# Two graph layers on one core: x loaded over all partitions, VectorE's first steps reordered, two more gathers in halves, the last V product moved

**Profiler page.** One profiled execution on the slowest core, in us unless ns is written; L12 is line 12 of the kernel. 1 busy time (PEld: TensorE's weight loads), 2 busy tenths in 40 slices (PEclk: granted clock), 3 DMA queues, 4 the chain that ended last, 5 costly groups with the idle time before them and its releaser, 6 DMA issues.

```text
span 1180.2 us, 19333 instructions
## 1 busy us (share of the span) xinstructions
PE 1089.3 (92%) x6929; PEld 704.4 (60%) x6929; DVE 893.1 (76%) x1492; ACT 507.8 (43%) x740; POOL 402.1 (34%) x329
## 2 busy tenths in 40 slices
PE   0569998999999999989999999999999999999988
PEld 0446686454454554456666666666666666666676
DVE  7989999999971107887787787787787787787763
ACT  1701312122122232065465465465465555555477
POOL 0700240222311200044344344444444434434456
PEclk9989999999999999999999999999999999999999
DMA  9443454453522101110020020010011011010010
GB/s 213 134 125 90 130 140 125 125 155 95 141 56 54 54 1 49 41 46 27 19 63 25 22 62 19 25 55 25 27 49 31 27 44 36 27 57 26 9 37 19
DMA packets 77131, 73.92 MB, mean 63 GB/s; under 512 B 4881, under 2 KB 71698, under 8 KB 77074
## 3 DMA queue, kind: packets, MB, share of 16 engines
q1 hardware_dynamic: 77074, 73.16, 22.9%
HBM read 47.98 MB, written 8.39 MB: 48 GB/s over the span
## 4 chain that ended last, share of the span: by engine, by line
PE 70%; DVE 17%; issue 5%; ACT 5%; POOL 2%; DMA 0%; DVEq 0%; ACTq 0%; POOLq 0%
PE banks L1143 23%; PE banks L687 11%; PE banks L1155 9%; PE banks L1159 9%; PE banks L1157 9%; DVE small L447 6%; PE banks L700 4%; PE banks L710 2%; ACT small L1077 2%; DVE big L476 2%; PE banks L733 1%; DVE adj_pair L458 1%; PE banks L1127 1%; DVE small L454 1%; POOL rows_a L382 1%
## 5 line engine op out<-in xcount | busy, mean ns | idle before, releaser
L912 POOL TENSOR_TENSOR small<-small 128x512 f16<-128x512 f32 x256 | 300.7, 1176 | 376.2 <-ACT small L1083 371.0
L1143 PE MATMUL banks<-small,h2t 128*128 128x512 f16 x1536 | 368.9, 380 | 10.2 <-ACT small L1067 4.7
L1077 ACT ACTIVATE small<-small,exp_bias,exp_scale 128x512 f32<-128x512 f32 x256 | 207.4, 810 | 267.8 <-DVE small L987 267.8
L687 PE MATMUL banks<-big 128*128 128x256 fp8e3 (+1 forms) x1408 | 241.3, 330 | 58.4 <-DVE big L476 58.4
L1155 PE MATMUL banks<-v_hi,small 128*128 128x257 f16 x1024 | 279.9, 273 | 3.7 <-ACT rows_b L1091 2.5
L1159 PE MATMUL banks<-v_hi,small 128*128 128x257 f16 x1024 | 279.5, 273 | 0.0
L1157 PE MATMUL banks<-v_lo,small 128*128 128x256 f16 x1024 | 279.1, 273 | 0.0
L953 DVE SCALAR_TENSOR_TENSOR big<-adj_pair,banks 128x512 f32<-128x512 uint8 x256 | 175.4, 686 | 122.8 <-PE banks L1143 120.6
L1143 PEld LDWEIGHTS banks<-small,h2t 128*128 128x128 f16 x1536 | 148.4, 98 | 155.6 <-DVE big L953 11.6
L687 PEld LDWEIGHTS banks<-big 128*128 128x128 f16 x1408 | 135.7, 97 | 157.4 <-issue 48.7
L987 DVE TENSOR_TENSOR small<-big,banks 128x512 f32<-128x512 f32 x256 | 173.0, 680 | 27.7 <-PE banks L1174 14.1
(11 more groups left out here) (112 smaller groups left out, 678.8 us busy)
## 6 DMA issues: line engine op xcount, KB each, us to landing
adj_pair<-in_adj SPq DMA_DIRECT2D x64, 256.0 KB, 2.8
adj_pair<-in_adj SPq DMA_DIRECT2D x22, 512.0 KB, 3.7
small<-adj_pair SPq DMA_DIRECT2D x88, 128.0 KB, 3.5
small<-in_adj SPq DMA_DIRECT2D x10, 512.0 KB, 3.7
small<-small SPq DMA_DIRECT2D x40, 128.0 KB, 3.5
h2t<-in_x SPq DMA_DIRECT2D x8, 512.0 KB, 10.5
rows_a<-in_x SPq DMA_DIRECT2D x8, 512.0 KB, 5.0
x_scratch<-rows_b SPq DMA_DIRECT2D x8, 512.0 KB, 3.9
```

The source lines that it names most:

```text
L687: last = nc.tensor.matmul(res_ps[c % 2][:, h, q], h_j[:, k, s, h * P:(h + 1) * P], chosen, start=(k == 0 and s == 0), stop=(k == KT - 1 an ...
L912: nc.gpsimd.tensor_tensor(p_lo[:, slot, :], p_32[:, slot, :], p_hi[:, slot, :], ALU.subtract)\
L1077: nc.scalar.activation(p_32[:, slot, :], p_32[:, slot, :], ACT.Exp, bias=exp_bias[:, :], scale=exp_scale[:, :])\
L1143: last = nc.tensor.matmul(qk_ps[turn(k) % QK_RING], h2t[:, h, s, k * P:(k + 1) * P], t_q[:, h, u, :], start=(n == 0), stop=(n == 5))
```

**Timings so far.**

| before | |
|---|---|
| median of 3 runs | 1183.23 us (1181.19 to 1183.37) |
| the profiled execution, its own time | 1181.98 us |
| its span in the trace | 1180.2 us |
| TensorE busy with matmuls | 1089.3 us, 92% |
| VectorE busy | 893.1 us, 76% |
| ScalarE busy | 507.8 us, 43% |
| GpSimd busy | 402.1 us, 34% |
| chain of work that ended last | TensorE 70%, VectorE 17%, ScalarE 5%, issue 5% |
| largest lines of that chain | scores 23%, gather 11%, values 27%, scan 6% |
| mean granted TensorE clock | 0.991 |

**Task.**

```python
# layer 0: the mean over the first 16 neighbours of each row, then an MLP
h = jnp.maximum(_layernorm(x, axis=-1), 0.0)
_, idx = jax.lax.top_k(adj.astype(jnp.float32), 16)
hidden = h + jnp.sum(h[idx], axis=1) / 16
x = x + jax.nn.relu(hidden @ W1 + b1) @ W2 + b2
# layer 1: attention under the mask, 4096 x 4096 scores
h = jnp.maximum(_layernorm(x, axis=-1), 0.0)
q, k, v = h @ Wq.T, h @ Wk.T, h @ Wv.T
scores = jnp.where(adj.T, q @ k.T, -1e30)
attn = jnp.where(adj.T, jax.nn.softmax(scores, axis=1), 0.0)
x = x + attn @ v
```

**Patch.** x is loaded by eight transfers that each cover all 128 partitions, in place of eight that each cover 32. VectorE's order from tile 2 to tile 5 is scan 2, scan 3, select 2, select 3, scan 4, the maxima of the weights, turns 2 and 3, select 4. On TensorE the weight products stand in the middle of the first gather, the transpose of the weight maxima stands ahead of the second half of chunk 0, and the scale broadcast stands at its end, ahead of the first MLP product. Chunks 3 and 4 are gathered in halves; the transposes of h2 in chunk 1 stand at k = 26 and 29; the second layer norm of chunk 4 stands behind tile 26. In layer 1 the last V product stands between the transpose and the spread of the first maxima, and its high and low parts inside the first chunk of values.

```diff
--- before.py
+++ after.py
@@ -47,9 +47,10 @@
 MASK_UNIT = 2.0 ** -6
 EPS = 1e-5
 TR_H2_AT = [20, 24]
+FIRST_TR_H2_AT = [26, 29]
 EARLY = 2
-HALVED = (0, 1, 2)
-LN2_BEHIND = {8: 0, 12: 1, 17: 2, 22: 3, 27: 4, 31: 5, 32: 6}
+HALVED = (0, 1, 2, 3, 4)
+LN2_BEHIND = {8: 0, 12: 1, 17: 2, 22: 3, 26: 4, 31: 5, 32: 6}
 H_SCALE = 2048.0
 P_SCALE = 16384.0
 NEG = -1.0e30
@@ -95,8 +96,7 @@
 
         @block.gpsimd
         def _(pool):
-            pool0(pool)
-            pool1(pool)
+            pool1(pool, pool0(pool))
 
         @block.vector
         def _(dve):
@@ -292,11 +292,10 @@
 
         def load_x(half):
 
-            for g in range(GR):
-                sp.dma_start(x_all[32 * g:32 * (g + 1), HK * half:HK * (half + 1), :]
-                             .rearrange("p (w b) m -> p w (b m)", b=4),
-                             x[g * GW + half * HW * P:g * GW + (half + 1) * HW * P, :]
-                             .rearrange("(w r b) m -> r w (b m)", r=32, b=4)).then_inc(x_loaded[half], 16)
+            for w in range(HW * half, HW * (half + 1)):
+                sp.dma_start(x_all[:, 4 * w:4 * (w + 1), :].rearrange("p b m -> p (b m)"),
+                             x.rearrange("(g w r b) m -> w g r (b m)", g=GR, w=NW, r=32)[w])\
+                    .then_inc(x_loaded[half], 16)
 
         def load_rows(c):
             if c > 0:
@@ -398,7 +397,7 @@
             ln2_low(c - 1)
             v_low(c - 1)
         ln2_low(NC - 1)
-        v_low(NC - 1)
+        return lambda: v_low(NC - 1)
 
 
     def vector(dve):
@@ -540,7 +539,7 @@
 
         def ln1_half(half):
             ln1.begin(half)
-            dve.wait_ge(x_loaded[half], 16 * GR)
+            dve.wait_ge(x_loaded[half], 16 * (NW // 2))
             last = row_stats(x_all[:, HK * half:HK * (half + 1), :], ln1_sets[half][0], range(HK))
             row_var(last, ln1, ln_ready, ln1_sets[half], HK)
             row_scale(ln1, std1_done, half + 1, ln1_sets[half]).then_inc(h_scaled, 1)
@@ -559,12 +558,19 @@
         turn(1)
         extend(2)
         scan(2)
+        extend(3)
+        scan(3)
         select(2)
-        extend(3)
-        for n in range(3, TILES + 1):
+        select(3)
+        extend(4)
+        scan(4)
+        setup_max()
+        turn(2)
+        turn(3)
+        extend(5)
+        select(4)
+        for n in range(5, TILES + 1):
             tile(n)
-            if n == 4:
-                setup_max()
             if n == 5:
                 setup_scale()
             if n == 6:
@@ -647,9 +653,9 @@
         act.wait_ge(w_loaded, 64)
 
         mlp_in(0)
-        mlp_relu(0)
         act.wait_ge(bc_done, 1)
         nc.scalar.activation(a_abs[:, 2:4], m_ps[:, P:P + 2], ACT.Copy).then_inc(bc_copied, 1)
+        mlp_relu(0)
         for c in range(1, NC):
             ln2_std(c - 1)
             ln2_rows(c - 1)
@@ -664,11 +670,8 @@
             mlp_relu(NC - 1)
             v_high(NC - 2)
 
-        def last_v():
-            copy_v(NC - 1)
-            v_high(NC - 1)
-
-        return last_relu, (lambda: ln2_std(NC - 1)), (lambda: ln2_rows(NC - 1)), (lambda: copy_h2t(NC - 1)), last_v
+        return last_relu, (lambda: ln2_std(NC - 1)), (lambda: ln2_rows(NC - 1)), (lambda: copy_h2t(NC - 1)), \
+            (lambda: copy_v(NC - 1)), (lambda: v_high(NC - 1))
 
 
     def tensor(pe):
@@ -756,21 +759,23 @@
             for tiles in ((0, 2), (2, TC)) if halves else ((0, TC),):
                 for k in range(0 if tiles[0] else first, KT):
                     gather_tile(c, k, tiles)
-                    if c > 0 and tiles[1] == TC and k in TR_H2_AT:
-                        transpose_h2(c - 1, [TR_H2_AT.index(k)])
+                    at = FIRST_TR_H2_AT if c == 1 else TR_H2_AT
+                    if c > 0 and tiles[1] == TC and k in at:
+                        transpose_h2(c - 1, [at.index(k)])
 
         pe.wait_ge(shared_consts, 4)
         for k in range(KT):
             gather_tile(0, k, (0, 2))
-        weights_1()
+            if k == HK - 1:
+                weights_1()
+        pe.wait_ge(max_ready, 2)
+        nc.tensor.transpose(m_ps[0:2, 0:P], a_abs[:, 0:2], ident[:, :]).then_inc(row_done, 1)
         for k in range(KT):
             gather_tile(0, k, (2, TC))
-            if k == 28:
-                pe.wait_ge(max_ready, 2)
-                nc.tensor.transpose(m_ps[0:2, 0:P], a_abs[:, 0:2], ident[:, :]).then_inc(row_done, 1)
+            if k == KT - 1:
+                pe.wait_ge(scale_ready, 1)
+                nc.tensor.matmul(m_ps[:, P:P + 2], ones[0:2, :], sc[:, 4:6], start=True, stop=True).then_inc(bc_done, 1)
         mlp_up(0)
-        pe.wait_ge(scale_ready, 1)
-        nc.tensor.matmul(m_ps[:, P:P + 2], ones[0:2, :], sc[:, 4:6], start=True, stop=True).then_inc(bc_done, 1)
         pe.wait_ge(bc_copied, 1)
         mlp_down(0)
         for c in range(1, NC):
@@ -786,7 +791,7 @@
             pe.wait_ge(h2_copied, DH * NC)
 
         return (lambda: mlp_up(NC - 1)), (lambda: mlp_down(NC - 1)), (lambda: transpose_h2(NC - 1)), h2_there, \
-            (lambda: v_product(NC - 1)), (lambda: pe.wait_ge(v_lo_done, NC))
+            (lambda: v_product(NC - 1)), (lambda: pe.wait_ge(v_copied, NC)), (lambda: pe.wait_ge(v_lo_done, NC))
 
     return sync, pool, vector, scalar, tensor
 
@@ -900,7 +905,7 @@
                 .then_inc(out_stored, 16)
         sp.wait_ge(out_stored, 16 * (NC - 1) + 16 * TC)
 
-    def pool(pool):
+    def pool(pool, last_v_low):
         nc.gpsimd.memset(exp_bias[:, :], math.log(P_SCALE)).then_inc(bias_set, 1)
 
         def low(c, k):
@@ -914,6 +919,8 @@
 
         for k in range(KT):
             low(0, k)
+            if k == 6:
+                last_v_low()
         with pool.Fori(1, NC) as c:
             for k in range(KT):
                 low(c, k)
@@ -1096,10 +1103,12 @@
                 exps(c, k)
                 if not first and k == 0:
                     rows_scaled(c - 1)
+                if first and k == 4:
+                    v_high()
                 if more2 and k - 1 in T_AT:
                     round_t(c + 2, T_AT.index(k - 1))
 
-        mlp_relu, ln2_std, ln2_rows, copy_h2t, v_high = finish
+        mlp_relu, ln2_std, ln2_rows, copy_h2t, copy_v, v_high = finish
         round_t(0, 0)
         mlp_relu()
         round_t(0, 1)
@@ -1108,7 +1117,7 @@
         round_t(1, 1)
         ln2_rows()
         copy_h2t()
-        v_high()
+        copy_v()
         act.wait_ge(bias_set, 1)
         chunk(0, first=True)
         with act.Fori(1, NC - 2) as c:
@@ -1184,13 +1193,15 @@
                 if k >= LAG:
                     values(c, k - LAG)
             for k in range(KT - LAG, KT):
+                if first and k == KT - TC:
+                    v_there()
                 if more and k == KT - LAG + 1:
                     transpose_max(c + 1)
                 if more and k == KT - LAG + 3:
                     spread_max(c + 1)
                 values(c, k)
 
-        mlp_up, mlp_down, transpose_h2, h2_there, v_product, v_there = finish
+        mlp_up, mlp_down, transpose_h2, h2_there, v_product, v_read, v_there = finish
         t_product(0, 0)
         mlp_up()
         t_product(0, 1)
@@ -1198,7 +1209,6 @@
         for k in range(KT):
             if k == KT - TC:
                 h2_there()
-                v_product()
             scores(0, k)
             if k in T_AT:
                 t_product(1, T_AT.index(k))
@@ -1206,9 +1216,10 @@
                 transpose_h2()
         scores(1, 0)
         transpose_max(0)
+        v_product()
+        spread_max(0)
         scores(1, 1)
-        spread_max(0)
-        v_there()
+        v_read()
         chunk(0, first=True)
         with pe.Fori(1, NC - 2) as c:
             chunk(c)
```

**Effect.** Slower: a run takes 0.97% more time than it did.

| | before | after |
|---|---|---|
| median | 1181.19 us (1179.02 to 1183.37, 5 runs) | 1192.74 us (1192.01 to 1196.45, 5 runs) |
| ratio after / before | | 1.0097, 95% interval 1.0076 to 1.0117 |
| the profiled execution, its own time | 1181.98 us | 1192.61 us |
| its span in the trace | 1180.2 us | 1190.7 us |

What follows compares the result with a forecast made beforehand. TensorE was taken to set the pace from about 74 us, almost without a gap. Gains and costs of 3.5 + 3.3 + 6.2 - 0.5 + 1.0 = 13.5 us led from 1183.2 to about 1170 us, range 1163.5 to 1177.

Steps and rivals of the forecast that it cites:

- The new x transfers bring nothing.: At the start: no gain from the new loading of x, since the second square root still stands behind ScalarE's first-half rows.
- Tile 3, for which the second half of the first gather waits, about 3.5 us earlier: First gather: two scans run beside GpSimd's h subtractions, so less of tile 2's selection is slowed; tile 3 about 3.5 us earlier.
- VectorE's lead: After the first gather: VectorE some 7 us ahead, as scale steps no longer wait at its end; closes the 3.3 us wait.
- The waits of 3.3 us for a tile and of 6.2 us for GpSimd's low part of h2 close.: TensorE's tile wait at about 199 us (3.3 us) and three h2 waits, chunks 1, 4 and 5 (6.2 us in all), go.
- Halves cost 0.5 us.: Gathering in halves: half products take 0.114 us each against 0.228 us for full ones; 0.5 us charged.
- The last V product moved: 1 us.: First maxima of layer 1: removes a 2.32 us VectorE gap but holds up the spreading, so about 1 us gained.
- The way to slower that was named: Half products at 0.1275 us cost 3.5 us in each of two chunks, waits only move: about 1186 us; chance slower 0.04.

**Why the prediction was wrong.**

The prediction was 1170 us; the kernel took 1192.74 us, against 1181.19 us before. The main cause is the new way of loading x: each of its transfers kept only four of the 16 DMA engines at work, so x came late and TensorE began 23.8 us late (67.42 against 43.63 us). The step of the prediction that failed is the one that put the cost of these transfers at nothing, and it decides the sign.

- **"The new x transfers bring nothing."** It was half right. A quicker arrival of x gains nothing: in a variant whose transfers also cover all 128 partitions, but read 512 rows that lie in a run, x landed early (6.0 us in place of 10.5 us in the median), and TensorE's first product still began at 43.85 us, since the square root of the second half stands behind ScalarE's rows of the first. But the transfers of the change do not land early. The prediction gave a reason why they could gain nothing, and none why they would cost nothing. **They are the main cause of the loss: put alone into the kernel before, they cost 22.9 us (1204.93 against 1182.05 us); with the old transfers put back, the change takes 1169.53 us, 12.5 us less than the kernel before (1182.05 us in the same runs).** The trace shows the mechanism: the source of each transfer is four blocks of rows, 1 MB apart, and the DMA share fell from about 1 to 0.26, 4.2 of 16 engines, at about 100 GB/s. With each transfer cut in two, so that each half reads two blocks, it was 0.13, 2.1 engines, at 52 GB/s; with a source of 128 runs of rows, one for each partition, it was 1.07 at 294 GB/s. In these transfers the number of engines follows the outermost dimension of the source, not the partitions that are written. The Trainium skill, page "DMA: Bandwidth & Descriptors", section "Why a DMA increments its semaphore by 16 and not by 1", has it as a rule: the engines are the largest number up to 16 that divides the slowest dimension of both patterns. The trace agrees: 4.2, 2.1 and all engines for dimensions of 4, 2 and 128.
- **Tile 3, for which the second half of the first gather waits, about 3.5 us earlier, by two scans beside GpSimd's subtractions.** This failed too. In the change with the old transfers, that half began 2.7 us later than before (76.81 against 74.14 us), and the first MLP product 3.5 us later (95.13 against 91.68 us). The prediction took the scan for an instruction that GpSimd doesn't disturb; the second one took 6.33 us in place of 4.44 us and the small step ahead of it 2.05 us, and the selection of tile 2, still slowed (2.56 us for its first step), began 8.1 us later (56.14 against 48.05 us). Tile 3 was selected no earlier than before (64.5 against 64.7 us), and its move, behind the later move of tile 2 in the same queue, was issued 3.8 us later (68.51 against 64.71 us). VectorE's lead was 3.0 us at the scan of tile 7 (99.38 against 102.42 us), not 7 us.
- **The waits of 3.3 us for a tile and of 6.2 us for GpSimd's low part of h2 close.** This held: none of them has a row in the change, with either transfers. Which of the moves closed which wait was not tried apart. Closing them gave more than their length, because in the kernel before TensorE's clock fell after two of them (below).
- **Halves cost 0.5 us.** The size held. The MLPs of two chunks lie 46.5 us apart where the chunk between is gathered in halves, and 46.2 us where it is gathered at once, 0.3 us each.
- **The last V product moved: 1 us.** This held for the waits. The lead of the change with the old transfers over the kernel before grew by 3.1 us, from 8.9 us at the first product of layer 1 (421.17 against 430.09 us) to 12.0 us at the first product behind the spreading of the first maxima and the scores beside it (496.40 against 508.39 us). In that stretch TensorE's two waits for VectorE's masked scores, ahead of the products for the next queries, took 3.1 us in place of 4.4 us, 1.3 us less. The product did hold up the spreading, as the prediction said: VectorE had the maxima ready at 492.21 us and the spreading began at 492.82 us. The other 1.8 us is TensorE's clock, which the prediction has no term for: two groups of six scores and the transposes of the maxima took 3.5 us in place of 5.3 us. The stretches from the last scores to the end of the spreading, before and in the change with the old transfers (length, busy time and count of TensorE, its weight loads, VectorE, ScalarE and GpSimd, then granted clock, DMA share, GB/s), have a mean granted clock of 0.72 and 1.00 of 2.4 GHz:

```profile
499.87:505.87 6.00, 5.99 (x24) 3.26 (x24) 2.27 (x7) 0.00 (x0) 0.00 (x0) 0.72 0.00 0
...
488.45:493.88 5.43, 5.43 (x43) 4.41 (x44) 2.28 (x7) 0.86 (x1) 0.00 (x0) 1.00 0.00 0
```

So without the transfers the sum was near, 12.5 us for the 13.5 us forecast, but partly by luck, as two errors nearly cancel: the start lost 3.5 us where a gain of 3.5 us was forecast, 7 us in all, while the clock gave some 4.7 us that the sum did not contain (2.9 us in layer 0, 1.8 us at the first maxima of layer 1). The way to slower that was named, half products at 0.1275 us in two more chunks, did not occur: they ran at 0.113 us. The 0.1275 us was read in the first chunk, right behind a wait of 11.46 us, where the granted clock was 0.72 at first (74 to 80 us).

The delay of the start is carried through almost whole, because TensorE sets the pace from there on. With each x transfer cut in two in this way its first product began 36.4 us later than with the change as made, and the time was 36.3 us longer.

**What to carry to other kernels.**

A transfer's cost can't be read from its bytes and partitions alone: look at the outermost dimension of both patterns, and afterwards at the DMA share, for a share of 0.26 with an engine waiting for that very transfer is a sign of idle DMA engines, not of a lack of bandwidth. Where a change has several parts, price each part that feeds the first work of the engine that sets the pace; a part that can gain nothing can still cost. Moving an instruction into the time of a contending engine helps only if the moved one itself doesn't contend.

**What the runs showed of the hardware that was not expected.**

- **A transfer on few engines also holds its queue.** Four x transfers took SyncE 12.76 us to issue at 20.64 us, against 2.04 us before; the moves of tile 0, on the same queue, took 8.62 us to issue in place of 2.59 us. So the second half of x was begun 6.0 us later (20.64 against 14.60 us) before its own slowness counted.
- **The scan and GpSimd block each other.** The scan of tile 3, which reads two streams of a tile, took 6.33 us and the four subtractions 15.37 us, against 4.44 us for an undisturbed scan and 12.23 us for the four in the kernel before, where the selection of tile 2 stood in this scan's place. The Trainium skill, page "SBUF — State Buffer", section "Who interferes with whom", says that a VectorE instruction with two inputs in SBUF contends with a GpSimd instruction that reads SBUF. These rows agree with it.
- **A short wait of TensorE can cost more than its length.** In the kernel before, TensorE waited 3.32 us up to 198.83 us and 2.91 us up to 322.85 us. In these stretches right after (columns as above; the clock is the third number from the right) the mean granted clock was 0.75 and 0.72 of 2.4 GHz, a mixture of the levels 1.2 and 2.4 GHz:

```profile
201.20:206.00 4.80, 4.80 (x19) 3.98 (x18) 4.70 (x6) 0.00 (x0) 0.00 (x0) 0.75 0.36 94
...
322.00:328.00 6.00, 5.15 (x19) 2.08 (x20) 5.96 (x5) 1.02 (x1) 0.80 (x1) 0.72 0.51 98
```

In the change with the old transfers, which lacks both waits, the stretch with the products of the first of these has a clock of 1.00:

```profile
197.50:203.00 5.50, 5.50 (x27) 4.85 (x27) 5.50 (x2) 0.78 (x1) 4.65 (x1) 1.00 0.45 90
```

The second product of the MLP took 8.35 us after the first wait and 7.07 us in a chunk without one, and 16 gather products took 5.38 us after the second and 3.78 us elsewhere: 2.9 us in all beside the 6.2 us of the two waits. This accounts for most of what lies between the 9.5 us of waits and the 12.4 us by which the change with the old transfers overtook the kernel before between the first MLP and that of chunk 6 (from 3.5 us behind to 8.9 us ahead).

It does not happen each time. In the kernel before, a wait of 2.64 us up to 133.69 us left the clock at 1.00 (130 to 140 us), and one of 1.98 us up to 499.87 us was followed by the 0.72 shown above. With the new transfers alone in that kernel it was the other way round: after the wait of 2.64 us the clock was 0.70 (155.3 to 159 us), and after one of 2.93 us it was 1.00 (343 to 347 us). So a wait's length alone does not tell whether the clock falls, and what does was not tried. The times of one kernel go with it: seven executions of the kernel before lie between 1178.79 us, at a mean clock of 0.994, and 1185.52 us, at 0.985.
